# Skip term of the recurrence: added by VectorE in the gate, in place of a product with a diagonal matrix on TensorE

**Trace summary.** The page is one execution under the profiler, slowest core; times in us unless marked ns, Lnnn a source line. Parts: engine busy times, 40 slices in busy tenths (PEclk is TensorE's granted clock), DMA queues, the critical chain, the costliest instruction groups (busy, mean ns, idle before and its releaser), DMA issues. The chain is left out here.

```text
span 2166.2 us, 30744 instructions
## 1 busy us (share of the span) xinstructions
PE 1716.8 (79%) x11090; PEld 1170.5 (54%) x11090; DVE 1338.0 (62%) x2233; ACT 1145.0 (53%) x2439; POOL 713.4 (33%) x549
## 2 busy tenths in 40 slices
PE   2959999974999993766799999982179999696488
PEld 1436666643666662644577777771035445475466
DVE  5279888836888987855345555526766666423422
ACT  3589888757888982222344343421156666443143
POOL 0047766602777771000000000010045566134014
PEclk9969999987999996788799999965589999798579
DMA  3013222200222322000000000000000000000100
GB/s 128 8 36 98 86 79 86 71 5 17 80 87 82 93 86 86 0 1 1 1 2 2 2 2 2 2 1 0 0 1 1 1 1 1 1 1 14 29 1 15
DMA packets 25114, 65.45 MB, mean 30 GB/s; under 512 B 5637, under 2 KB 7941, under 8 KB 24325
## 3 DMA queue, kind: packets, MB, share of 16 engines
q1 hardware_dynamic: 24389, 62.72, 9.3%
q10 hardware_dynamic: 576, 0.76, 0.2%
HBM read 61.18 MB, written 2.29 MB: 29 GB/s over the span
## 5 line engine op out<-in xcount | busy, mean ns | idle before, releaser
L830 DVE TENSOR_TENSOR_SCAN hidden<-keep,add_ps 128x746 f32<-128x746 f32 x256 | 429.9, 1699 | 45.2 <-PE add_ps L713 35.5
L794 ACT ACTIVATE keep<-steps,decay 128x744 f32<-128x744 f32 x256 | 232.4, 909 | 68.6 <-DVE hidden L830 65.2
L870 POOL TENSOR_TENSOR flipped<-hidden,c_all 128x746 f32<-128x746 f32 x126 | 205.8, 1638 | 72.2 <-DVE hidden L830 64.4
L1544 DVE TENSOR_REDUCE f_tops<-f_s_ps 128x1 f32<-128x256 f32 (+2 forms) x384 | 134.9, 412 | 139.3 <-PE f_s_ps L1378 139.1
L1515 ACT ACTIVATE f_probs<-f_r_ps 128x746 f32<-128x746 f32 (+2 forms) x192 | 109.4, 580 | 191.9 <-PE f_r_ps L1437 191.9
L1882 POOL TENSOR_SCALAR a_probs<-a_probs,a_inverse 128x373 f32<-128x373 f32 (+1 forms) x128 | 161.3, 1272 | 109.9 <-DVE a_inverse L2041 109.9
L783 ACT ACTIVATE scaled<-drive,b_turned 128x256 f32<-128x256 f32 (+1 forms) x384 | 189.5, 493 | 10.2 <-PE add_ps L713 9.6
L713 PEld LDWEIGHTS add_ps<-early_weights,scaled 128*128 128x128 f32 (+1 forms) x1152 | 146.1, 147 | 83.0 <-issue 52.7
L739 PE MATMUL y_ps<-flipped,early_weights 128*128 128x512 f32 (+3 forms) x512 | 186.7, 490 | 3.7 <-POOL flipped L870 1.5
L713 PE MATMUL add_ps<-early_weights,scaled 128*128 128x128 f32 (+1 forms) x1152 | 172.5, 279 | 20.4 <-DVE add_ps L819 13.5
L785 ACT ACTIVATE scaled<-drive,b_turned 128x128 f32<-128x128 f32 (+1 forms) x384 | 148.3, 386 | 0.0
(11 more groups left out here) (390 smaller groups left out, 3650.5 us busy)
## 6 DMA issues: line engine op xcount, KB each, us to landing
c_all<-bc_rows SPq DMA_DIRECT2D x128, 373.0 KB, 3.4
late_weights<-w SPq DMA_DIRECT2D x1, 3770.5 KB, 12.5
early_weights<-w SPq DMA_DIRECT2D x1, 2165.5 KB, 18.1
rows<-r SPq DMA_DIRECT2D x1, 1656.0 KB, 11.9
x_sb<-x SPq DMA_DIRECT2D x1, 1544.0 KB
sel_f<-sel SPq DMA_DIRECT2D x1, 1024.0 KB
bc_rows<-low SPq DMA_DIRECT2D x16, 46.6 KB, 1.5
a_o_rows<-a_o SPq DMA_DIRECT2D x4, 186.5 KB, 5.3
```

Source lines behind the costliest of these rows:

```text
L794: act.activation(both(keep[h])[:, :, 1:T], of_pair(steps, h, c)[:, :, 1:T], ACT.Exp, scale=decay[:, 1, h * NS + n:h * NS + n + 1]).then_in ...
L830: dve.tensor_tensor_scan(hidden[h], keep[h], add_ps[:, h, first:first + wide], 0.0, ALU.mult, ALU.add).then_inc(hidden_ready, 1)
L870: pool.tensor_tensor(seen[u % 8], hidden[h], c_all[g % 2], ALU.mult).then_inc(seen_ready, 1)
L1544: dve.tensor_reduce(tops[g][0:m, qt, col:col + 1], s_ps[0:m, slot(k), 0:w], AX.X, ALU.max, negate=True).then_inc(s_drained, 1)
```

**Starting point.**

- median of 3 runs: 2169.49 us (2168.16 to 2172.78)
- profiled execution, its span: 2168.0 us, 2166.2 us
- busy, whole span: TensorE, VectorE, ScalarE, GpSimd: 1716.8, 1338.0, 1145.0, 713.4 us
- the two `scan` stages, first to last recurrence (L830): from 141.8 and from 541.4 us to about 427 and 824 us
- 256 recurrences on VectorE: 429.9 us, 1.70 us each
- wait of VectorE for the output ahead of `add_output` (L842), the six inside the stages: 0.23, 2.47, 3.19, 0.23, 2.76, 0.23 us
- the same, at the two ends of the stages: 2.14, 2.14 us

**Task.**

```python
def selective_scan(u, dt, A, Bm, Cm, Dp):
    dA = jnp.exp(dt[..., None] * A)
    dBu = (dt * u)[..., None] * Bm[:, :, None, :]
    def step(h, inp):
        dA_t, dBu_t, C_t = inp
        h = dA_t * h + dBu_t
        return (h, jnp.einsum('bdn,bn->bd', h, C_t))
    ...
    return ys.swapaxes(0, 1) + u * Dp
...
    y = selective_scan(u, dt, A, Bm, Cm, Dp)
    y = y * jax.nn.silu(gate)
    return jnp.einsum('btd,hd->bth', y, outproj_w)
```

**Change tried.** The products of `conv_in` with the diagonal matrix `skip` on TensorE are gone; the first sums of a pair open the accumulator in their place. In the gate VectorE now makes `conv_in * D + y_ps` for both halves, and then multiplies each by the gates, so that it runs four instructions of 746 columns in place of two. Making the matrix `skip` in `project` stays.

```diff
-                        def skips(c, h):
-                            if c > 0:
-                                pe.wait_ge(mixed, c)
-                            for k, (lo, hi) in enumerate(chunks[h]):
-                                pe.matmul(y_ps[:, h * wide + lo:h * wide + hi], skip[:, h, :], in_line(conv_in, h, c)[:, lo:hi],
-                                          start=(h == 0 or k == 1), stop=False, skip_group_check=True)
-
                         def sums(u):
...
-                            for lo, hi in chunks[h]:
-                                mm = pe.matmul(y_ps[:, h * wide + lo:h * wide + hi], ident, seen[u % 8][:, lo:hi], start=False, stop=(u % units >= units - 2),
+                            if u % units == 0 and u > 0:
+                                pe.wait_ge(mixed, u // units)
+                            for k, (lo, hi) in enumerate(chunks[h]):
+                                mm = pe.matmul(y_ps[:, h * wide + lo:h * wide + hi], ident, seen[u % 8][:, lo:hi],
+                                               start=(u % units == 0 or (u % units == 1 and k == 1)), stop=(u % units >= units - 2),
                                                skip_group_check=True)
...
-                            if n == 2 and c > 0:
-                                skips(c, 0)
...
                             if n == (2 if c > 0 else 0):
-                                if c == 0:
-                                    skips(c, 0)
-                                skips(c, 1)
                                 open_to = units * (c + 1)
...
                         def gate(c):
...
                             for h in range(2):
-                                dve.tensor_tensor(gated[:, h, :, 0:T], of_pair(gates, h, c), both(y_ps[:, h * wide:(h + 1) * wide]), ALU.mult).then_inc(gated_ready, 1)
+                                dve.scalar_tensor_tensor(gated[:, h, :, 0:T], of_pair(conv_in, h, c), W(f"skip{l}", h, h + 1), both(y_ps[:, h * wide:(h + 1) * wide]),
+                                                         ALU.mult, ALU.add).then_inc(skipped, 1)
+                            for h in range(2):
+                                dve.wait_ge(skipped, 2 * c + h + 1)
+                                dve.tensor_tensor(gated[:, h, :, 0:T], gated[:, h, :, 0:T], of_pair(gates, h, c), ALU.mult).then_inc(gated_ready, 1)
```

More of the change, by code:

```diff
@@ L680, in scan @@
                     keep_ready, hidden_ready, seen_ready, seen_summed = semaphore("keep_ready"), semaphore("hidden_ready"), semaphore("seen_ready"), semaphore("seen_summed")
-                    last_seen = semaphore("last_seen")
+                    last_seen, skipped = semaphore("last_seen"), semaphore("skipped")
                     gated_ready, o_ready, mixed, zeroed = semaphore("gated_ready"), semaphore("o_ready"), semaphore("mixed"), semaphore("keep_zeroed")
```

**Estimate beforehand.** In the recurrence VectorE is nearly always busy, taking turns with TensorE at one accumulator where a pair ends it. +14.7 - 5.8 - 6.6 = +2.3 us, plus some 10 us of clock: +12 us, shaded down to 2180 us, between 2171 and 2188.

**Effect.** Slower: a run takes 1.6% more time than it did.

The changed kernel takes 2204.98 us (median of 4 runs, 2203.59 to 2205.94) against 2169.51 us; the ratio is 1.016, 95% interval 1.0146 to 1.0174. It is 35.5 us slower. The forecast was 2180 us with a range of 2171 to 2188, so the direction held and the time lies far outside.

The account below looks back on a forecast made before the run.

Parts of the forecast that it names:

- The added VectorE instructions lie on the path in full, 14.7 us: In the gates: 16 added VectorE instructions of 0.92 us each cost 14.7 us, since the next recurrence waits for the gate.
- The start of each stage gains 2.9 us, because VectorE no longer waits behind the skip products: At each stage's start: VectorE's 4.31 us wait for placed inputs shrinks by 2.9 us, 5.8 us for both stages.
- The wait of VectorE for the first inputs placed after a gate shrinks by 1.1 us, six times, 6.6 us in all, for want of skip products ahead of them: After a gate: VectorE's 1.30 us wait behind skips and sums loses about 1.1 us, six times, 6.6 us.
- The clock falls at the three boundaries where it had held, some 10 us in all: At three of six boundaries: longer TensorE idling costs about 2.6 us each in the output wait, 0.7 us after, some 10 us.
- Nothing happens outside the recurrences: In the code outside the recurrence stages: the prediction gave no term for any change of time there.
- The strongest way to the other side, the clock holding at all six boundaries: At six boundaries: TensorE's shifted phase holds the clock, saving about 8 us, giving 2164 us; chance of over 0.2% faster 0.08.

**Why the prediction was wrong.**

The direction was right, the size was not: 35.5 us where 10.5 us were forecast. The main cause of the loss is TensorE's clock: the longer gate between two pairs of sequences keeps TensorE idle for 3.9 to 4.1 us in place of 2.1 to 2.4 us, and it came back at half clock at six of six boundaries in place of three. The two recurrence stages take 22.6 us more, 607.8 against 585.1 us. VectorE is busy 523.0 us in them in place of 508.8 us (+14.2 us), it waits 28.2 us in place of 13.4 us for the output products (+14.8 us), and 5.7 us less ahead of its recurrences; 0.7 us less in front of smaller ones. With the long gate kept but TensorE given products to do meanwhile, the wait at each of the six inner boundaries fell from 3.65 to 0.22 us and the stages took 587.1 us. The same filling of the gate in the kernel before, with four products in place of six, brought its stages to 575.9 us (one profiled execution of each; unchanged stages repeated within 0.5 us). So with the clock held in the gate on both sides the change costs 587.1 - 575.9 = 11.2 us there; the other 22.6 - 11.2 = 11.4 us are the clock in the gate. The 11.2 us hold some clock as well, since in the changed kernel with the filled gate TensorE still ran at a mean of 0.55 for a while behind each output. Another 13.9 us were lost behind the recurrences, in code that is the same; there too the granted clock is lower (0.51 for 0.71 in one stretch), and a mere delay of the kernel before lost 11.1 us.

Point by point:

- **The added VectorE instructions lie on the path in full, 14.7 us.** Held. Both groups of the gate together take 29.2 us against 14.0 us, 15.2 us more by their rows and 14.2 us more busy time in windows. The one that adds the skip term takes 980 ns, not 919 ns as the old gate.
- **The start of each stage gains 2.9 us, because VectorE no longer waits behind the skip products.** Held: the waits of 4.31 and 4.20 us became 1.61 us twice, 5.3 us against 5.8 us.
- **The wait of VectorE for the first inputs placed after a gate shrinks by 1.1 us, six times, 6.6 us in all, for want of skip products ahead of them.** This step failed. The six waits sum to 10.0 us before, with 0.4 us more one recurrence earlier at one boundary, and to 10.0 us after. The price of the skip products was read at full clock. After the change placing and sums run at half clock: six placings take 1.48 us, not 0.81 us, and eight sum products 3.87 us where they took 2.67 us. With the skip products left out and the old, short gate kept, the wait did go at the one boundary where the clock held throughout (0.20 us in place of 1.30 us), so the forecast relief was right for that condition, and it was 1.42 to 2.92 us at the five others; all the relief was worth 3.6 us in the stages, the starts included. The skip products also filled a time in which TensorE now waits for the recurrence, for 1.4 to 1.7 us; with the gate filled, TensorE came back from just that hole at a mean clock of 0.55.
- **The clock falls at the three boundaries where it had held, some 10 us in all.** The mechanism was right, the size too small. Idle for 3.9 to 4.1 us in place of 2.1 to 2.4 us, TensorE came back at 0.50 at all six boundaries. But the three that were slow already became slower too, from 2.47, 3.19 and 2.76 to 3.65 us, and the waits at the two ends of the stages grew from 2.14 to 3.19 and 3.10 us. The sum is 14.8 us. The Trainium skill ("TensorE: Matmul & The Clock Gate", section "HAM oscillation — how this bites in real kernels") describes a kernel in which a wait in every tile puts the engine back to half rate each time; this trace agrees, with six drops at six boundaries.
- **Nothing happens outside the recurrences.** The prediction put this at nothing without a reason; it is its largest miss, 13.9 us. Without it the kernel would have been 21.6 us slower, which is still above the upper end of the range, 18.5 us. From the memset behind the recurrences to the end the kernel takes 1327.3 us in place of 1313.4 us. The kernel before, with nothing but a delay of 26.8 us there, took 1324.5 us for that part, and 35.5 us more as a whole; with a delay of 3.3 us it took 1313.8 us, and was not slower (2170.93 against 2171.01 us). The changed code is therefore not needed for such a loss. The changed kernel with the filled gate reached the memset only 1.2 us later than the kernel before and still took 1324.7 us from there, with half clock in the same stretches as the changed kernel. What goes with the loss is when the clock changes: behind that memset the code is the same everywhere, yet the granted clock first rose after 13.5 us in the two kernels that took 1313.4 and 1313.8 us, and after 14.0 to 14.7 us in the six that took 1324.5 to 1328.5 us. The Trainium skill, on the same page (section "Part 1: The HAM clock gate (the "warmup" mystery)"), says that the chip samples activity on a free-running basis that does not restart with the kernel; the traces agree in that the same code met the first rise at 13.5 to 14.7 us. Times that scatter from run to run would be expected from it too, and there the runs agree in part only: one kernel spread from 2160.0 to 2174.3 us, but the changed one repeated itself from 2203.59 to 2205.94 us and the one late by 26.8 us from 2202.04 to 2206.58 us, which stays unexplained.
- **The strongest way to the other side, the clock holding at all six boundaries.** It did not come by itself; made by hand in the changed kernel it gives 2182.39 us, still slower than before. There the code behind the recurrences took 11.3 us more than in the kernel before, so in the two recurrence stages alone it was 2.0 us slower (587.1 against 585.1 us).

What is open: 13.9 us of the later loss against 11.1 us from the delay alone (8.7 us by the medians); the two came to lie at other times, and no kernel was run that puts the unchanged one exactly 21.7 us late. That the clock's changes are the cause there, and not only what goes with the loss, is argued: no kernel was run with TensorE kept busy in that part. Why the kernel before falls so well there was not tried either.

**What to carry to other kernels.**

An instruction added to one engine in a stretch where the engines take turns is paid twice: once in its own time, and once more if it stretches the idle time of TensorE so far that the next products run at half clock. Look for the boundaries of the kernel before that already show a low clock; they say how near the others are to it, and work that seems worth removing may be what keeps the clock up. Untouched code can pay too: six of the seven kernels compared with the one before lost 11 to 15 us of 1313 us in code that none of them had edited, one of them after a shift of only 1.2 us. So read the time of a change from the stage it acts in, and the rest apart.

**What the runs showed of the hardware.**

- An idle time of TensorE of 3.9 to 4.1 us ended in a granted clock of 0.50 at six of six boundaries, one of 2.1 to 2.4 us in the kernel before at three of six. The length alone does not tell: 2.42 us kept the full clock, 2.25 us did not. Even one of 1.72 us was followed by a stretch at 0.55, when another of 1.12 us had ended 4.5 us ahead of it.
- Four products of 128x256 columns in a gate of the kernel before, whose result nobody uses, made it 0.2% faster (0.998, 0.9963 to 0.9996): work for nothing that pays by the clock.
- The kernel before repeated itself closely in one set of runs (2166.98 to 2172.66 us in 11) and had one run of 2180.47 us in another (2168.7 to 2173.84 us in the other 18). The one without its skip products spread from 2168.48 to 2180.0 us in 8; why is open.
